# Reordered pieces in the first half of a two-attention block, and the FFN's inner sum on VectorE

**Profile.** How to read it: one execution, slowest core, us unless ns; L and a number is a source line. 1 busy time by engine, 2 the same in 40 slices (tenths; PEclk the granted TensorE clock), 3 DMA queues, 4 the chain that set the end, 5 groups by cost and what they waited for, 6 DMA issues and landing times.

```text
span 2664.4 us, 54649 instructions; the slowest of 8 cores (2651.8 to 2664.4 us)
## 1 busy us (share of the span) xinstructions
PE 2216.4 (83%) x21607; PEld 1362.6 (51%) x21866; DVE 1241.7 (47%) x2588; ACT 1491.7 (56%) x1929; POOL 497.6 (19%) x457
## 2 busy tenths in 40 slices
PE   4788788898899986788988999898987888988853
PEld 2355456566666654445554646464554444545421
DVE  3166666555555544432232332323222455766665
ACT  2232223222222222368888889787887878888720
POOL 0000000000000000010010000100000447678776
PEclk9999899999999998999999999999998989999975
DMA  9034343311111122200000000000003202212221
GB/s 292 32 80 111 86 107 84 82 56 56 56 56 56 40 87 82 70 19 8 17 23 6 22 6 18 11 18 9 8 6 106 72 25 89 87 62 84 86 81 48
DMA packets 62296, 156.12 MB, mean 59 GB/s; under 512 B 7969, under 2 KB 24353, under 8 KB 61538
## 3 DMA queue, kind: packets, MB, share of 16 engines
q1 hardware_dynamic: 59184, 143.68, 15.9%
q0 software_dynamic: 1024, 8.39, 2.4%
q10 hardware_dynamic: 1842, 0.54, 0.1%
HBM read 110.64 MB, written 58.72 MB: 64 GB/s over the span
## 4 chain that ended last, share of the span: by engine, by line
PE 62%; DVE 16%; ACT 7%; issue 6%; POOL 6%; DMA 2%; another core or an unknown queue 1%; ACTq 0%; POOLq 0%; DVEq 0%; SPq 0%
PE SB L1081 9%; PE F L1027 9%; PE AVB L1109 8%; PE AV L978 7%; PE SA L959 7%; PE F L1055 5%; ACT attB L1655 4%; DVE bnst L1157 3%; PE F L935 3%; POOL ff L826 3%; PE F L1067 3%; PE F L921 2%; PE F L1009 1%; PE F L879 1%; POOL ytB L832 1%
## 5 line engine op out<-in xcount | busy, mean ns | idle before, releaser
L1655 ACT ACTIVATE attB<-SB,negCB 128x1024 bf16<-128x1024 f32 (+3 forms) x1152 | 1153.3, 1045 | 232.1 <-PE SB L1081 180.0
L1109 PEld LDWEIGHTS AVB<-VB,attB 128*128 128x128 bf16 x8448 | 380.0, 98 | 212.1 <-issue 88.4
L1081 PE MATMUL SB<-Q,K 64*128 64x512 bf16 (+3 forms) x2304 | 434.9, 373 | 62.4 <-ACT attB L1655 61.4
L1109 PE MATMUL AVB<-VB,attB 128*128 128x65 bf16 x8448 | 455.1, 195 | 16.7 <-DVE ctxn L1468 12.2
L1617 ACT ACTIVATE attA<-SA,cst 128x256 bf16<-128x256 f32 x272 | 124.9, 467 | 343.6 <-PE SA L959 339.7
L1027 PE MATMUL F<-BT,wrB 128*128 128x512 bf16 x923 | 264.7, 384 | 23.1 <-DVE K L1407 6.8
L959 PE MATMUL SA<-qbA,XT 128*128 128x256 bf16 (+1 forms) x2176 | 276.0, 272 | 5.0 <-ACT attA L1617 4.9
L978 PE MATMUL AV<-Va,attA 128*128 128x512 bf16 x983 | 270.1, 397 | 4.7 <-issue 1.1
L1261 DVE TENSOR_TENSOR asum<-asum,attA 128x256 f32<-128x256 f32 (+1 forms) x256 | 106.7, 417 | 329.0 <-ACT attA L1617 326.0
L959 PEld LDWEIGHTS SA<-qbA,XT 128*128 128x128 bf16 x2176 | 210.5, 99 | 84.1 <-issue 11.3
L807 POOL TENSOR_SCALAR_AFFINE_SELECT attB<-attB 128x256 bf16<-128x256 bf16 x160 | 65.6, 410 | 767.9 <-ACT attB L1655 767.9
(11 more groups left out here) (167 smaller groups left out, 2518.8 us busy)
## 6 DMA issues: line engine op xcount, KB each, us to landing
xp<-x SPq DMA_DIRECT2D x64, 512.0 KB, 5.3
xs<-xp SPq DMA_DIRECT2D x32, 512.0 KB, 3.3
xtB<-xs SPq DMA_DIRECT2D x32, 512.0 KB, 8.0
out<-xtB SPq DMA_DIRECT2D x32, 512.0 KB, 3.5
b_scr<-lntA SPq DMA_DIRECT2D x32, 256.0 KB, 2.4
btin<-b_scr SPq DMA_DIRECT2D x32, 256.0 KB, 6.4
c_scr<-ctxT SPq DMA_DIRECT2D x64, 128.0 KB, 1.9
CTX<-c_scr SPq DMA_DIRECT2D x8, 1024.0 KB, 5.8
```

Source lines behind the costliest of these rows:

```text
L1081: mm = e.matmul(M.SB[g % 2][:, h, qo:512], M.K[p % NR][64 * h:64 * h + 64, kc * 128:(kc + 1) * 128], M.Q[p % NR][64 * h:64 * h + 64, q0 + ...
L1109: mm = e.matmul(M.AVB[:, h, 66 * t:66 * t + 65], M.attB[:, g % 3, h, t * 128:(t + 1) * 128], M.VB[p % NR][:, kc, h, 0:65], start=(n == 0 a ...
L1655: q.on(e.activation(M.attB[:, g % 3, :, qo:512], M.SB[g % 2][:, :, qo:512], AF.Exp, bias=M.negCB[:, 8 * p + i:8 * p + i + 1])).then_inc(P. ...
```

**Timings so far.**

| | before |
|---|---|
| time, median of 3 runs (lowest to highest) | 2668.73 us (2667.24 to 2920.74) |
| profiled execution's own time | 2665.97 us |
| its span (slowest core; all cores) | 2664.4 us (2651.8 to 2664.4) |
| TensorE busy | 2216.4 us (83%) |
| ScalarE busy | 1491.7 us (56%) |
| VectorE busy | 1241.7 us (47%) |
| GpSimd busy | 497.6 us (19%) |

**Computes.**

```python
x = x + attn_a(layernorm(x))   # q, k, v of full width 1024, one head, causal, scores / sqrt(1024)
x = x + ffn(layernorm(x))
x = x + attn_b(layernorm(x))   # 16 heads of 64, causal; inside: y = in + heads @ Wo, layernorm(y) * gamma + beta
x = x + ffn(layernorm(x))      # the same FFN weights

def ffn(x):
    s = einsum('btd,dm->btm', x, Win) + bin_
    h = relu(s[..., None] * W1 + b1)            # 64 x 16
    g = einsum('btmh,mh->btm', h, W2) + b2      # the inner sum
    return einsum('btm,md->btd', g, Wout) + bout
```

**Patch.** In the first half the pieces are put in another order. For the next chunk, q' now precedes v, and the squares (nsq), their sums (nmm) and the bound (nfin) are separate pieces with pieces of q' or v between them; the squares wait for their own four parts of q'. The reciprocal root on ScalarE becomes a piece of its own (Trst, Frst, Lrst), placed behind other pieces, and empty pieces ("gap") space the FFN's pieces out. In both halves the matmuls of Fstack go: Fsum adds the two accumulators and then the partition halves and the constant on VectorE. In the second half Fhid goes from GpSimd, and VectorE does the inner features in pairs there too; the model's constants follow.

```diff
@@ -77,31 +77,26 @@
     return (n * each, [(item + (s,), each) for s in range(n)])
 
 
-def ffn_pieces(ph, u):
-    out = [one(0.0, "Fstat", ph, u), one(0.0, "Faff", ph, u, 0), one(0.0, "Faff", ph, u, 1),
-           sliced(4, 0.21, "Ftr", ph, u, 0), sliced(4, 0.21, "Ftr", ph, u, 1),
-           sliced(4, 0.24, "Fproj", ph, u)]
-    out += [one(0.0, "Fmid", ph, u, j) for j in range(0, 8, 2)]
-    out += [sliced(2, 0.45, "Fstack", ph, u)]
-    out += [one(0.25, "Fout", ph, u, t, oh) for t in range(2) for oh in range(2)]
-    out += [one(0.0, "Fstore", ph, u)]
-    return out
-
-
 def plan_a(plan):
     def emit(pieces):
         Filler(plan, pieces).rest()
 
     def t_pieces(c):
-        out = [one(0.0, "Tstat", c), one(0.0, "Taff", c, 0), one(0.0, "Taff", c, 1),
-               sliced(4, 0.21, "Ttr", c, 0), sliced(4, 0.21, "Ttr", c, 1)]
+        out = [one(0.0, "Tstat", c), one(0.0, "Trst", c), one(0.0, "Taff", c, 0),
+               one(0.0, "Taff", c, 1), sliced(4, 0.21, "Ttr", c, 0), sliced(4, 0.21, "Ttr", c, 1)]
         if c >= 2:
             out.append(one(0.0, "xload", "res", c - 2))
         return out
 
     def f_pieces(c):
-        out = ffn_pieces("A", c) + [one(0.0, "Lstat", c), one(0.0, "Lout", c, 0),
-                                    one(0.0, "Lout", c, 1)]
+        out = [one(0.0, "Fstat", "A", c), one(0.0, "Frst", "A", c), one(0.0, "Faff", "A", c, 0),
+               one(0.0, "Faff", "A", c, 1), sliced(4, 0.21, "Ftr", "A", c, 0),
+               sliced(4, 0.21, "Ftr", "A", c, 1), sliced(4, 0.24, "Fproj", "A", c)]
+        out += [one(0.0, "Fmid", "A", c, j) for j in range(0, 8, 2)]
+        out += [one(0.0, "Fsum", "A", c)]
+        out += [one(0.25, "Fout", "A", c, t, oh) for t in range(2) for oh in range(2)]
+        out += [one(0.0, "Fstore", "A", c), one(0.0, "Lstat", c), one(0.0, "Lrst", c),
+                one(0.0, "Lout", c, 0), one(0.0, "Lout", c, 1)]
         if c + 4 < NQA:
             out.append(one(0.0, "xload", "in", c + 4))
         elif c + 2 < NQA:
@@ -117,6 +112,19 @@
     def norm_pieces(c):
         return [one(0.0, "nsq", c, 0), one(0.54, "nmm", c, 0), one(0.0, "nsq", c, 1),
                 one(0.54, "nmm", c, 1), one(0.0, "nfin", c)]
+
+    def qv_pieces(c, with_q):
+
+        qs, vs, ns = q_pieces(c) if with_q else [], v_pieces(c), norm_pieces(c)
+        return (qs[:4] + ns[:1] + qs[4:] + vs[:1] + ns[1:3] + vs[1:2] + ns[3:] + vs[2:])
+
+    def beside(t, f):
+
+
+        gap = [one(0.0, "gap")]
+        return (f[:1] + t[:1] + 3 * gap + f[1:4] + gap + t[1:2] + f[4:5] + t[2:3] + f[5:6]
+                + t[3:4] + f[6:7] + t[4:5] + f[7:9] + t[5:] + f[9:11] + 2 * gap + f[11:12] + gap
+                + f[12:18] + 3 * gap + f[18:])
 
     def product(which, between):
         for k in range(8):
@@ -154,11 +162,10 @@
     for c in range(NQA):
         main = []
         if c + 1 < NQA:
-            main = v_pieces(c + 1) + (q_pieces(c + 1) if c > 0 else []) + norm_pieces(c + 1)
+            main = qv_pieces(c + 1, c > 0)
         t = t_pieces(c + 2) if c + 2 < NQA else []
         f = f_pieces(c - 1) if c > 0 else []
-        aux = f[0:3] + t[0:1] + f[3:4] + t[1:2] + f[4:5] + t[2:3] + f[5:6] + t[3:] + f[6:]
-        fill = Filler(plan, spread(main, aux, 2))
+        fill = Filler(plan, spread(main, beside(t, f), 2))
         reserve = 4.2 if main else 0.0
         n = 2 * c + 2
         plan.append(("S", c, 0))
@@ -229,12 +236,12 @@
 
 
     PE = {"op": 0.22, "Ftr": 0.13,
-          "Fproj": 0.23, "Fstack": 0.45, "Fout": 0.25, "ctr": 0.25}
+          "Fproj": 0.23, "Fout": 0.25, "ctr": 0.25}
     DVE = {"op": 0.75,
            "ostat": 1.6, "onorm": 0.85, "Fstat": 3.1, "Faff": 0.85, "Ftr": 0.7, "Fproj": 0.45,
-           "Fmid": 0.5, "Fstack": 0.45, "Fout": 0.7, "ctr": 0.45, "bfin": 1.3}
+           "Fmid": 1.95, "Fsum": 1.0, "Fout": 0.7, "ctr": 0.45, "bfin": 1.3}
     ACT = {"orst": 0.6, "Frst": 0.6}
-    POOL = {"ostat": 2.4, "onorm": 4.8, "Fhid": 0.7}
+    POOL = {"ostat": 2.4, "onorm": 4.8}
     LAG = {"cload": 5.0, "pload": 8.0}
     HOP = 0.12
 
...
@@ -422,11 +425,8 @@
                 one(0.0, "Faff", "B", u, 0), one(0.0, "Faff", "B", u, 1),
                 sliced(4, 0.13, "Ftr", "B", u, 0), sliced(4, 0.13, "Ftr", "B", u, 1),
                 sliced(4, 0.24, "Fproj", "B", u)]
-        for j in range(8):
-            mid += [one(0.0, "Fhid", "B", u, j)]
-            mid += [one(0.0, "Fmid", "B", u, j - 1)] if j else []
-        mid += [one(0.0, "Fmid", "B", u, 7)]
-        mid += [sliced(2, 0.45, "Fstack", "B", u)]
+        mid += [one(0.0, "Fmid", "B", u, j) for j in range(0, 8, 2)]
+        mid += [one(0.0, "Fsum", "B", u)]
         mid += [one(0.25, "Fout", "B", u, t, oh) for t in range(2) for oh in range(2)]
         mid += [one(0.0, "Fstore", "B", u)]
     return ops, nrm, ffn, mid
@@ -452,9 +452,10 @@
     pp = proj_pieces(0)
     at = next(n for n, z in enumerate(pp) if z[1][0][0] == ("kq", "k", 0, 7, 0))
     at_v = next(n for n, z in enumerate(pp) if z[1][0][0] == ("bv", 0, 0, 0))
-    first = (last[:3] + blocks(0, 13) + last[3:4] + blocks(13, 14) + last[4:5] + blocks(14, 15)
-             + last[5:10] + blocks(15, 21) + last[10:11] + blocks(21, 22) + last[11:13]
-             + blocks(22, 23) + last[13:] + blocks(23, 30)
+    first = (last[:1] + blocks(0, 5) + last[1:4] + blocks(5, 13) + last[4:5] + blocks(13, 14)
+             + last[5:6] + blocks(14, 15) + last[6:11] + blocks(15, 21) + last[11:12]
+             + blocks(21, 22) + last[12:14] + blocks(22, 23) + last[14:18] + blocks(23, 26)
+             + last[18:] + blocks(26, 30)
              + [one(0.0, "bload", 30), one(0.0, "bload", 31)]
              + pp[:at] + v[:4] + blocks(30, 32) + pp[at:at_v] + v[4:5] + [one(0.1, "bound", 0)]
              + v[5:7] + [one(0.0, "brst", 0)] + v[7:] + [one(0.0, "bneg", 0),
...
@@ -818,13 +824,6 @@
             q.wait_ge(P.d_tri, 1)
             q.on(e.affine_select(out=M.tri, in_=M.tri, compare_op=ALU.is_ge, fill=HIDE, base=0,
                                  pattern=[[1, 128]], channel_multiplier=-1)).then_inc(P.g_tri, 1)
-        elif kind == "Fhid":
-            ph, u, j = a
-            b, use = tb.bank["Fproj", ph, u]
-            q.wait_ge(P.f_out[b], use)
-            q.wait_ge(P.d_g, 8 * (NQA + u) + j - 1)
-            q.on(e.tensor_scalar(M.ff[:, 1 + j % 2, :], M.ff[:, 0, :], M.w1p[:, j:j + 1],
-                                 M.nb1p[:, j:j + 1], ALU.mult, ALU.max)).then_inc(P.g_h, 1)
         elif kind == "onorm":
             m, t = a
             xt, y = M.xt[:, 4 * (m % 2) + t, :], M.yt[:, t % 2, :]
@@ -1000,20 +999,10 @@
                               start=(ic == 0), stop=(ic == 7))
             if s == 3:
                 mm.then_inc(P.f_mm[b], 1)
-        elif kind == "Fstack":
-            ph, u, s = a
-            if s == 0:
-                bank(it[:-1])
-            b = tb.bank[it[:-1]][0]
-            q.wait_ge(P.d_g, 8 * (u + (NQA if ph == "B" else 0)) + 7 + s)
-            mm = e.matmul(M.F[b][0:64, 0:QA], M.stack2, M.ff[:, 3 + s, :], start=(s == 0),
-                          stop=(s == 1))
-            if s == 1:
-                mm.then_inc(P.f_mm[b], 1)
         elif kind == "Fout":
             ph, u, t, oh = a
             bk = bank(it)
-            out_of_bank(("Fstack", ph, u))
+            q.wait_ge(P.d_ga, ffn_nth(ph, u) + 1)
             e.matmul(bk, M.g_aug[:, t * 128:(t + 1) * 128], M.wout[:, oh * 512:(oh + 1) * 512],
                      start=True, stop=True).then_inc(P.f_mm[tb.bank[it][0]], 1)
         elif kind == "kq":
...
@@ -1217,8 +1206,8 @@
             q.on(e.tensor_copy(dst, six(M, u))).then_inc(P.d_evac, 1)
         elif kind == "nsq":
             c, g = a
-            b, use = tb.bank["q", c, 7]
-            q.wait_ge(P.f_out[b], use)
+            for jc in range(4 * g, 4 * g + 4):
+                own(("q", c, jc))
             if nth[it] > 1:
                 old = ("nmm", c, 0) if g else ("nmm", c - 1, 1)
                 b, use = tb.bank[old]
...
@@ -1297,30 +1286,13 @@
             q.wait_ge(P.cst_in, 16 * 9)
             q.on(e.tensor_scalar(M.ff[:, 0, :], bk[:, 0:QA], M.binp, None, ALU.add)
                  ).then_inc(freed, 1)
-        elif kind == "Fmid" and a[0] == "B":
-            ph, u, j = a
-            n = 8 * (NQA + u) + j
-            if j == 0:
-                b, use = tb.bank["Fstack", *((ph, u - 1) if u else ("A", NQA - 1))]
-                q.wait_ge(P.f_mm[b], use)
-            q.wait_ge(P.d_g, n - 1)
-            q.wait_ge(P.g_h, nth["Fhid", ph, u, j])
-            hb, gb = M.ff[:, 1 + j % 2, :], M.ff[:, 3 + j % 2, :]
-            if j < 2:
-                q.on(e.tensor_scalar(gb, hb, M.w2p[:, j:j + 1], None, ALU.mult)
-                     ).then_inc(P.d_g, 1)
-            else:
-                q.on(e.scalar_tensor_tensor(gb, hb, M.w2p[:, j:j + 1], gb, ALU.mult, ALU.add)
-                     ).then_inc(P.d_g, 1)
         elif kind == "Fmid":
             ph, u, jj = a
```

(66 more changed lines are left out.)

**Outcome.** Change in run time: +2.7%.

The change made the kernel slower. Its time is 2739.14 us (median of 4 runs, 2734.88 to 2749.59); against the kernel before, run on the same chip, the ratio is 1.027, 95% interval 1.0256 to 1.0284. The profiled execution's span is 2738.4 us, 74.0 us more than before. Now and then an execution of any of these kernels, the one before included (its 2920.74 us), runs with a lower clock on some of the cores and takes some per cent longer; the ratios leave such executions out.

A forecast was written before the change was run, and what follows sets the result against it. TensorE was taken as longest engine in the first half, with TensorE, ScalarE, VectorE and GpSimd sharing the second attention's last part. Savings of about 50 and 35 us gave 2668.7 - 85 = 2584 us, range 2535 to 2635 us.

The forecast's parts named there:

- the 50 us forecast for it: First half, 130 to 1110 us: less waiting, fewer matmuls and 10 us of new waits sum to about 50 us saved.
- followed by spaced-out output matmuls: First half: earlier squares and a sum with spaced output matmuls take 35 us from TensorE's waits of 23.7 and 22.0 us.
- New waits for reordered banks give back 10 us: First half: the new order of pieces causes new waits for banks, which cost 10 us of the gain.
- The 64 fp32 matmuls: First half: these matmuls go, at most 32 us at 503 ns each, of which 20 us were counted.
- The squares ahead of their sums: First half: squares of q' queued a piece earlier should take most of TensorE's 23.7 us wait for them.
- the weight of ScalarE's wait: First half: ScalarE's 229.8 us behind the statistics lie mostly off the path; 5 us were counted.
- minus 35 us forecast: Second half: relief of GpSimd, VectorE and TensorE sums to about 35 us saved.
- 8 x 0.41 us: Second half: VectorE's products per FFN unit, within 7.1 us plus about 0.9 us for the two sums.
- some 5 us each: Second half, end: the last two FFN units stand alone, so some 5 us are saved at each.
- half of TensorE's 59 us: Second half, before the last two FFN units: half of TensorE's fp32 matmul time (24.9 us) and waiting (34.2 us) saved.
- the forecast's slower case: Second half: VectorE's extra 48 us holds up evictions; with the first half's gain lost to bank waits, about 2715 us.

**Why the prediction was wrong.**

The forecast was 2584 us and the kernel takes 2739 us. **The main cause is the order of the first half, which holds 49.2 of the 74.0 us that the span grew: it puts TensorE's next matmul behind longer stretches of VectorE's queue in two places, and TensorE, the longest engine there, waits 67.6 us at the one (the FFN's output matmuls, behind VectorE's sum) and 68.1 us at the other (the transposes, behind the normalisation) from 130 to 1110 us.** Three empty pieces ahead of the FFN's output matmuls alone took the first of them to 9.2 us and brought the start of attention b from 1196.7 to 1135.6 us; the input statistics moved behind the FFN's normalisation alone brought it to 1165.2 us; both together to 1093.8 us, against 1147.5 us before the change. So with these two places put right the first half is 53.7 us shorter than in the kernel before, close to the 50 us forecast for it. That the two numbers are close is partly chance, since one of the forecast's terms, the fp32 matmuls, was worth nothing in the old order, and no run took these 53.7 us apart.

**The sum, "followed by spaced-out output matmuls", would cost TensorE less waiting: this step failed.** The pieces are spaced by slots of a list, and its clock counts TensorE's time only; a piece of VectorE costs nothing in it. One chunk of the changed kernel shows what this does, first TensorE, then VectorE (start, duration, line and what the idle time waited for):

```profile
387.92 0.60 PE L942 MATMUL F<-sqA,ones 128*128 128x256 bf16 x4
393.64 0.59 PE L1006 MATMUL F<-wout,g_aug 65*128 65x512 bf16 x1 [5.12 <-DVE g_aug L1320]
```

```profile
388.41 0.42 DVE L1250 TENSOR_TENSOR asum<-asum,attA 128x256 f32<-128x256 f32 x1 [2.71 <-ACT attA L1590]
388.75 0.73 DVE L1298 TENSOR_SCALAR ff<-ff,cst 128x256 f32<-128x256 f32 x2
389.40 0.87 DVE L1307 SCALAR_TENSOR_TENSOR ff<-ff,cst 128x256 f32<-128x256 f32 x2
390.19 0.42 DVE L1220 TENSOR_REDUCE cst<-F 128x1 f32<-128x256 f32 x1
390.52 0.73 DVE L1298 TENSOR_SCALAR ff<-ff,cst 128x256 f32<-128x256 f32 x2
391.17 0.88 DVE L1307 SCALAR_TENSOR_TENSOR ff<-ff,cst 128x256 f32<-128x256 f32 x2
391.96 0.69 DVE L1216 TENSOR_TENSOR sqA<-qbA 128x1024 bf16<-128x1024 bf16 x1
392.56 0.42 DVE L1313 TENSOR_TENSOR ff<-ff 128x256 f32<-128x256 f32 x1
393.02 0.48 DVE L1320 SCALAR_TENSOR_TENSOR g_aug<-ff,cst 64x256 bf16<-64x256 f32 x1
```

VectorE idles 2.71 us for the exponential of the current step, and only then gets to two pairs of inner features, a maximum, the squares and the two sums, 5.1 us in order. TensorE has one group of 0.60 us to put against it, and its own queue is in order too: the score and value matmuls of attention a that stand behind the output matmul are work that it can't reach, although the exponential that they needed had ended at 388.4 us. This repeats in nearly every chunk (14 waits, the longest 7.6 us).

**"New waits for reordered banks give back 10 us": this term was mis-sized, and the waits were of another kind: 68.1 us at the transposes, 6.3 us before.** The statistics of chunk c+2 now stand in VectorE's queue ahead of the normalisation of the FFN's tile, and they need x, whose buffer comes free only when an earlier chunk has left it: in the chunk below the load is issued at 351.8 us, just behind the normalisation of that earlier chunk (349.8 us). A chunk of the changed kernel, VectorE:

```profile
362.48 2.47 DVE L1146 BATCH_NORM_STATS2 bnst<-xp 128x6 f32<-128x512 f32 x4 [4.66 <-DMA xp<-x]
364.98 0.28 DVE L1150 BATCH_NORM_AGGREGATE mv<-bnst 128x2 f32<-128x12 f32 x2
365.20 0.69 DVE L1216 TENSOR_TENSOR sqA<-qbA 128x1024 bf16<-128x1024 bf16 x1
365.81 1.53 DVE L1156 TENSOR_SCALAR lntA<-xp,mv,rst 128x1024 bf16<-128x1024 f32 x2
```

The FFN's own statistics were done at 357.8 us; its normalised tile comes at 366.6 us, behind 4.66 us of waiting for the load and 3.3 us of other work, most of it the other chunk's statistics, and TensorE stood 9.24 us ahead of that transpose. The chain of waits from 300 to 500 us puts 13.0% on the load of x. VectorE's own idle time behind the load looked harmless, 13.2 us in five waits from 130 to 1110 us. The five waits of TensorE just behind them sum to 36.2 us, since VectorE still had the other chunk's statistics to do after the load; the other ten, 31.9 us, come with no wait for the load. At 608.6 us, for one, TensorE has waited 2.60 us, and VectorE came to the normalisation without idling, behind 2.47 us of the other chunk's statistics.

**The 64 fp32 matmuls were to be worth 20 us: they had taken 20.4 us, and their going was worth nothing.** With the whole old order of the first half and only the sum moved to VectorE, attention b starts at 1154.8 us, 7.3 us later than before. TensorE's wait ahead of them went from 22.0 to 43.5 us, by about as much as they had taken: it now waits for VectorE's sum in the time in which it had been adding. Its granted clock from 130 to 1110 us was 0.92 there and 0.95 before; what part that has in the 7.3 us, no run shows.

**The squares ahead of their sums: right** (23.7 to 1.4 us), and so was the weight of ScalarE's wait: it fell by 172.0 us, and the start of attention b did not show it.

**The second half, minus 35 us forecast, plus 25 us measured: the busy and waiting time taken from GpSimd and TensorE was counted as time of the kernel.** The work there is placed by a model that reads its prices from the source. With the new prices it left 80 output projection matmuls and 4 FFN units behind attention b, where the old left 64 and 3, and the stretch behind attention b grew from 101.7 to 123.9 us. With the changed kernel's instructions in the old places the second half took 1530.0 us, against 1541.9 with the new ones and 1516.9 before: half of the loss is the placing. In those old places the step can be judged by itself. Behind attention b, where "some 5 us each" were counted for the last two FFN units, the stretch was 5.4 us shorter (96.3 in place of 101.7 us). Inside attention b, where half of TensorE's 59 us of fp32 matmuls and waits was counted as saved, 18.5 us were lost (1433.7 in place of 1415.2 us). In its last part TensorE there waited 13.1 us for the normalised tile of the second FFN, 4.6 us before, at a granted clock of 0.91, 0.94 before; which of VectorE's longer queue and the clock makes the 18.5 us is left open. With the products back on GpSimd, in a third placing, the second half took 1562.9 us, so going back was no cure either. The forecast's own terms here, twice 5 us and half of 59 us, also add up to 39.5 us and not to 35.

VectorE's part was also sized too low: 8 x 0.41 us for the products of a unit, from a half in which GpSimd is idle. From 2000 us to the end they took 0.636 us each, the longest, beside GpSimd's passes, 2.50 us. VectorE's busy time in the second half grew by 70 us (639.6 to 709.8 us), where the forecast's slower case had 48.

The strongest slower case named in the prediction, 2715 us by longer VectorE work that holds up evictions, was near in size by chance and not in kind: most of the loss came from the first half, where VectorE's busy time hardly grew (602.1 to 610.4 us).

**What to carry to other kernels.**

A list that interleaves engines by one engine's time hides the other engines' queues: ahead of a matmul that needs a chain on another engine, count that chain's own microseconds, in its queue's order, and put that much ready work of TensorE between. A piece that may wait for a transfer goes behind the pieces that others need at once, on every in-order engine. When an instruction is taken away, look at what stood in front of it: if that was a wait for the same chain, the time can stay, as the 20.4 us of matmuls here became 21.5 us of waiting; and where a model in the source places work by prices, a changed price is a change of order, to be timed by itself.

**What the runs showed of the hardware.**

VectorE's fp32 products from SBUF to SBUF stood still while GpSimd ran two-input passes over SBUF. In the changed kernel, first GpSimd, then VectorE, around 2638 us:

```profile
2638.02 2.39 POOL L831 TENSOR_TENSOR ytB<-ytB,gamB 128x1024 f32<-128x1024 f32 x1
2640.49 2.34 POOL L834 TENSOR_TENSOR xtB<-xtB,ytB 128x1024 f32<-128x1024 f32 x1
```

```profile
2638.14 4.84 DVE L1304 TENSOR_SCALAR ff<-ff,cst 128x256 f32<-128x256 f32 x2
2642.90 0.72 DVE L1298 TENSOR_SCALAR ff<-ff,cst 128x256 f32<-128x256 f32 x2
```

Two products that take 0.61 us elsewhere took 4.84 us and ended with GpSimd's two passes; then the next two took 0.72 us. Over the second half L1298 has a median of 407 ns, as in the first half, and a longest of 2504 ns: a few long ones, beside such passes, make the mean of 636 ns. The Trainium skill, page "SBUF — State Buffer", section "SBUF: two separate sides", says that VectorE and GpSimd share a pair of ports which is locked for a whole instruction, so that the other "fully blocks"; it says this of VectorE's instructions in a two-port mode or with two inputs from SBUF. The trace agrees for these products, with about 2.4 us per blocked one; which mode they ran in, it does not show. These waits lengthen VectorE's queue; what they cost the kernel no run took apart. With the products back on GpSimd the kernel was no faster, but the pieces were then placed otherwise.

The granted clock, a mean between TensorE's levels of 1.2 and 2.4 GHz, was lower where TensorE idled more: from 300 to 600 us it was 0.89 in the changed kernel with 237.4 us busy, 0.95 before with 261.0 us, and 0.94 with 258.5 us when only the output matmuls stood further behind the sum. Right behind the 5.12 us wait shown above, from 393.6 to 398.9 us, it was 0.50, and from 400 to 405 us 1.00. Four value matmuls of attention a in each of the two stretches:

```profile
395.30 1.91 PE L977 MATMUL AV<-Va,attA 128*128 128x512 bf16 x4
400.40 1.03 PE L977 MATMUL AV<-Va,attA 128*128 128x512 bf16 x4
```

So a wait can cost more than its own length. No run here took the clock's share of the loss apart from the waits.
